# Sorted tokens in tiles that cross class borders, one expert per unit, tiles gathered by GpSimd

## What was changed

Classes are put in an order in which neighbours share an expert. The second part has 64 tiles of 128 sorted tokens that run on across the borders of classes, and 155 units (`NU = 2 * 64 + 28 - 1`), each of one tile and one expert. GpSimd gathers a tile with an indirect DMA by the row numbers that VectorE finds (`find_rows`), and each unit adds its weighted result into the tile's rows. The table with expert and tile of each unit is larger and takes more VectorE steps. A row now carries 8 weights, one for each expert (139 words for 133). The store of `no_row` is gone. The copy from PSUM of the turned tile moves from ScalarE to VectorE.

```diff
+NT = 64
+NU = 2 * NT + NC - 1
+LATE = NC
+AHEAD = 5
+ROW = TOK + 1                       # TOK = P + 2 + E
-XR = 8
-WR = 3
+XR = 24
+WR = 6
+HR = 4
+XN = 4
@@ sync engine
-            sp.dma_start(sorted_rows.rearrange("(c r) w -> r c w", r=REGION)[0:P],
-                         no_row[:, None, :].broadcast_to([P, NC, ROW])).then_inc(no_rows_stored, 16)
-            for n in range(NT):
-                if n >= XR:
-                    sp.wait_ge(o_stored[n % XR], 16 * (n // XR))
-                first = sp.value_load(tile_rows[0:1, 0, n:n + 1], min_val=0, max_val=NC * REGION - P)
-                sp.dma_start(xt[:, n % XR, :], sorted_rows[bass.ds(first, P), :]).then_inc(xt_loaded[n % XR], 16)
@@ gpsimd
-            for n in range(NT):
-                pool.wait_ge(o_step, OS * n + OS)
+            def load_tile(q):
+                if q % 16 == 0:
+                    pool.wait_ge(rows_known, q // 16 + 1)
+                if q >= XR:
+                    pool.wait_ge(xn_ready, q - XR + 1)
                 nc.gpsimd.indirect_dma_start(
-                    out=out_v, out_offset=bass.IndirectOffsetOnAxis(ap=xt[:, n % XR, TOK:TOK + 1].bitcast(I32), axis=0),
-                    in_=o_sb[:, n % XR, :], ...).then_inc(o_stored[n % XR], 16)
+                    out=rows[:, q + 1, :].bitcast(I32), out_offset=None, in_=sorted_rows.bitcast(I32),
+                    in_offset=bass.IndirectOffsetOnAxis(ap=row_of[:, q:q + 1], axis=0)).then_inc(tile_loaded[q % XR], 16)
+            def store_tile(q):
+                pool.wait_ge(o_added, min(2 * q + LATE + 1, NU))
+                nc.gpsimd.indirect_dma_start(
+                    out=out_v, out_offset=bass.IndirectOffsetOnAxis(ap=rows[:, q + 1, TOK:TOK + 1].bitcast(I32), axis=0),
+                    in_=rows[:, q + 1, 0:P], in_offset=None).then_inc(o_stored, 16)
+            pool.wait_ge(rows_sorted, 16 * N_GRAPHS)
+            first_store = 22
+            stored = 0
+            for q in range(NT):
+                load_tile(q)
+                if q >= first_store and (q - first_store) % 2 == 1:
+                    store_tile(stored)
+                    stored += 1
+            for q in range(stored, NT):
+                store_tile(q)
@@ scalar
+            for q in range(5):
+                normalise(q)
+            for n in range(NU):
                 gelu(n)                                  # 2 activations a unit, 4 a tile before
+                if n % 2 == 0 and n // 2 + 5 < NT:
+                    normalise(n // 2 + 5)
@@ vector: the table
+            def find_rows(c):
+                at = slot_no[:, 16 * c:16 * c + 16]
+                nc.vector.tensor_tensor(passed[:, :, :], at[:, :, None].broadcast_to([P, 16, NC]),
+                                        after[:, None, :].broadcast_to([P, 16, NC]), ALU.is_ge).then_inc(table_step, 1)
+                nc.vector.tensor_tensor(passed[:, :, :], passed[:, :, :], skip[:, None, :].broadcast_to([P, 16, NC]),
+                                        ALU.mult).then_inc(table_step, 1)
+                nc.vector.tensor_reduce(row_f[:, :], passed[:, :, :], AX_X, ALU.add).then_inc(table_step, 1)
+                nc.vector.tensor_tensor(row_of[:, 16 * c:16 * c + 16], at, row_f[:, :], ALU.add).then_inc(rows_known, 1)
+            for c in range(4):
+                find_rows(c)
...
+            nc.vector.tensor_tensor(units[:, :, :], unit_no[:, None, :].broadcast_to([P, E, UP]),
+                                    unit_at[:, :, None].broadcast_to([P, E, UP]), ALU.is_equal).then_inc(table_step, 1)
@@ vector: the units
+            def copy_xnT(q):
+                dve.wait_ge(xnT_done, q + 1)
+                nc.vector.tensor_copy(xnT[:, q + 1, :], q_ps[:, (q % 2) * 512:(q % 2) * 512 + P]).then_inc(xnT_ready, 1)
+            def combine(n, tile, cw):
                 dve.wait_ge(down_done, n + 1)
-                nc.vector.scalar_tensor_tensor(out=o_sb[:, n % XR, :], in0=at_ps[:, n % 2, 0:P], scalar=t[:, CWA:CWA + 1],
-                                               in1=t[:, 0:P], op0=ALU.mult, op1=ALU.add).then_inc(o_step, 1)
-                dve.wait_ge(o_step, OS * n + 1)
-                nc.vector.scalar_tensor_tensor(out=o_sb[:, n % XR, :], in0=at_ps[:, n % 2, P:2 * P],
-                                               scalar=t[:, CWB:CWB + 1], in1=o_sb[:, n % XR, :],
-                                               op0=ALU.mult, op1=ALU.add).then_inc(o_step, 1)
+                if n >= 1:
+                    dve.wait_ge(o_added, n)
+                o = rows[:, bass.ds(within(tile, NT), 1), 0:P].rearrange("n o d -> n (o d)")
+                nc.vector.scalar_tensor_tensor(out=o, in0=at_ps[:, n % 3, 0:P], scalar=rows_flat[:, bass.ds(cw + CW, 1)], in1=o,
+                                               op0=ALU.mult, op1=ALU.add).then_inc(o_added, 1)
+            for n in range(NU):
+                e, tile, cw = load_numbers(TAB_E + n + AHEAD, 3, UP)
+                if n + AHEAD < NU:
+                    copy_weights(n + AHEAD, e)
+                if n % 2 == 0 and n // 2 + 3 < NT:
+                    copy_xnT(n // 2 + 3)
+                combine(n, tile, cw)
@@ tensor: 15 small matmuls make the table, then
+            def up(n, tile):
+                pe.wait_ge(weights_ready, n + 1)
+                pe.wait_ge(xnT_ready, min(n // 2 + 1, NT))
+                if n >= 3:
+                    pe.wait_ge(hid_ready, n - 2)
+                for c in range(HC):
+                    last = nc.tensor.matmul(wh_ps[:, n % 3, c * P:(c + 1) * P], unit_w[:, n % WR, c * P:(c + 1) * P],
+                                            xnT[:, bass.ds(tile, 1), :], start=True, stop=True)
+                last.then_inc(up_done, 1)
+            for q in range(3):
+                turn(q)
+            pe.wait_ge(table_ready, 1)
+            tiles = load_numbers(TAB_TILE, 1)
+            up(0, tiles[0])
+            up(1, tiles[1])
+            for n in range(NU):
+                e, tile = load_numbers(TAB_E + n, TAB_TILE + 2 - TAB_E)
+                if n % 2 == 0 and n // 2 + 3 < NT:
+                    turn(n // 2 + 3)
+                if n + 2 < NU:
+                    up(n + 2, tile)
+                down(n, e)
```

More of the change, by code:

```diff
@@ L35 @@
 WB = 3
-BOUNDED = "the table holds numbers of experts, 0 to 7"
+BOUNDED = "the table holds numbers of experts (0 to 7), of tiles (0 to 64) and offsets made of both"
 EPS = 1e-5
@@ L116, in build @@
         rowinv = sb("rowinv", [P, GB])
[L117 removed]
+        rows = sb("rows", [P, N_GRAPHS + 1, ROW])
         logits = sb("logits", [P, N_GRAPHS, E])
@@ L123, in build @@
         top = sb("top", [P, GB, E])
+        key2 = sb("key2", [P, GB, E])
+        top2 = sb("top2", [P, GB, E])
+        weight = sb("weight", [P, GB, E])
         small = sb("small", [P, 16, GB])
@@ L132, in build @@
         count = sb("count", [P, NC])
-        tiles_i = sb("tiles_i", [P, NC], I32)
         cum = sb("cum", [P, 2, NC])
[L135 to L146, removed]
+        before = sb("before", [P, NC])
+        skip = sb("skip", [P, NC])
+        passed = sb("passed", [P, 16, NC])
+        row_f = sb("row_f", [P, 16])
+        row_of = sb("row_of", [P, NT], I32)
+        bounds = sb("bounds", [P, 2])
+        until = sb("until", [P, NC])
+        here = sb("here", [P, NC])
+        here_e = sb("here_e", [P, E, NC])
+        used = sb("used", [P, E])
+        used_before = sb("used_before", [P, E, E])
+        place_in = sb("place_in", [P, E])
+        used_total = sb("used_total", [P, 1], BF16)
+        unit_at = sb("unit_at", [P, E])
+        units = sb("units", [P, E, UP], BF16)
+        table = sb("table", [1, TAB], I32)
+        xn = sb("xn", [P, XN, P])
+        hid = sb("hid", [P, HR, HC, P])
         consts = sem("consts")
@@ L195, in build @@
         table_ready = sem("table_ready")
-        xt_loaded = [sem(f"xt_loaded{k}") for k in range(XR)]
+        starts_done = sem("starts_done")
+        rows_known = sem("rows_known")
+        tile_loaded = [sem(f"tile_loaded{k}") for k in range(XR)]
         xn_ready = sem("xn_ready")
@@ L204, in build @@
         down_done = sem("down_done")
-        o_step = sem("o_step")
-        o_stored = [sem(f"o_stored{k}") for k in range(XR)]
+        o_added = sem("o_added")
+        o_stored = sem("o_stored")
         LS = 4
@@ L516, in _ @@
[L516 to L520, removed]
+                if n >= HR:
+                    act.wait_ge(down_done, n - HR + 1)
+                for c in range(HC):
+                    last = nc.scalar.activation(hid[:, n % HR, c, :], wh_ps[:, n % 3, c * P:(c + 1) * P], ACT.Gelu,
+                                                bias=unit_w[:, n % WR, B1 + c:B1 + c + 1])
@@ L606, in of_x1 @@
                     dve.wait_ge(x1_ready, i + 1)
-                last = nc.vector.bn_stats(bn[:, k, :], rows[:, i * GB + k, 0:P])
+                last = nc.vector.bn_stats(bn[:, k, :], rows[:, 1 + i * GB + k, 0:P])
                 if k == GB - 1 and i + 4 >= NG:
```

(55 more changed lines are left out.)

266 lines of the change are left out of this document (115 added, 151 removed).

## The computation

```python
def gnn(h, adj, W, a):                          # h: 64 x 128 x 128
    Wh = h @ W
    e = leaky_relu((Wh @ a[:128])[:, :, None] + (Wh @ a[128:])[:, None, :], 0.2)
    return softmax(where(adj > 0, e, NEG_INF), axis=2) @ Wh

def ffn(x, gate_w, gate_b, W1, b1, W2, b2):     # E = 8 experts, D = 128, H = 256
    xf = x.reshape(-1, 128)                     # 8192 tokens
    probs = softmax(xf @ gate_w + gate_b)
    top2_vals, top2_idx = top_k(probs, 2)       # two experts of eight for each token
    cw = zeros((8192, 8)).at[arange(8192)[:, None], top2_idx].add(top2_vals)
    return sum(cw[:, e, None] * (gelu(xf @ W1[e] + b1[e]) @ W2[e] + b2[e]) for e in range(8))

x = x + gnn(layernorm(x), adj, W, a)
x = x + ffn(layernorm(x), ...)
```

## Where the time went without the edit

| what | before |
|---|---|
| median time, 3 runs | 406.56 us (404.39 to 409.12) |
| profiled execution: span | 403.0 us |
| TensorE matmul busy | 317.4 us (79%) |
| VectorE busy | 242.9 us (60%) |
| ScalarE busy | 244.7 us (61%) |
| GpSimd busy | 187.6 us (47%) |
| chain that ended last | PE 49%, POOL 18%, DVE 11%, issue 9%, DMA 6% |
| mean DMA rate | 69 GB/s |

### Its profile

The page is one execution under the profiler, slowest core; times in us unless marked ns, Lnnn a source line. Parts: engine busy times, 40 slices in busy tenths (PEclk is TensorE's granted clock), DMA queues, the critical chain, the costliest instruction groups (busy, mean ns, idle before and its releaser), DMA issues.

```text
span 403.0 us, 9305 instructions
## 1 busy us (share of the span) xinstructions
PE 317.4 (79%) x2354; PEld 284.4 (71%) x2362; DVE 242.9 (60%) x1003; ACT 244.7 (61%) x779; POOL 187.6 (47%) x204
## 2 busy tenths in 40 slices
PE   7496797798775572210999999999999999999990
PEld 4274675675653461100999999899999999999980
DVE  4226879789788687640266565555566565565550
ACT  3354576576574320001888788787787877888850
POOL 5701410276766578772144444444444444444441
PEclk9868789969896865555899999999999999999996
DMA  7943003246921111111112222222222212212100
GB/s 206 306 124 85 21 0 107 66 119 140 164 50 47 34 36 47 54 55 47 38 46 58 53 59 58 65 57 64 54 69 61 61 47 51 57 51 57 47 3 0
DMA packets 42231, 27.85 MB, mean 69 GB/s; under 512 B 5224, under 2 KB 40070, under 8 KB 42182
## 3 DMA queue, kind: packets, MB, share of 16 engines
q1 hardware_dynamic: 37222, 18.69, 19.8%
q0 software_dynamic: 4960, 8.58, 7.2%
HBM read 16.78 MB, written 12.23 MB: 72 GB/s over the span
## 4 chain that ended last, share of the span: by engine, by line
PE 49%; POOL 18%; DVE 11%; issue 9%; DMA 6%; ACT 3%; SPq 1%; POOLq 0%; ACTq 0%; DVEq 0%
PE at_ps L1149 20%; PE wh_ps L1128 17%; POOL sorted_rows L319 12%; POOL rstd L328 4%; PE at_ps L1147 3%; DMA xt<-sorted_rows 3%; PE q_ps L1118 2%; DMA out_x<-o_sb,xt 2%; PE wh_ps L1018 2%; DVE rows L587 2%; DVE bn L607 1%; DVE bn L615 1%; ACT wh L381 1%; DVE lrelu L560 1%; PE q_ps L1042 1%
## 5 line engine op out<-in xcount | busy, mean ns | idle before, releaser
L346 POOL DMA_INDIRECT out_x<-o_sb,xt x91 | 89.0, 978 | 121.1 <-DVE o_sb L951 119.8
L500 ACT ACTIVATE hid<-wh_ps,pair_w 128x128 f32<-128x128 f32 x364 | 103.6, 369 | 16.9 <-PE wh_ps L1128 16.8
L1149 PE MATMUL at_ps<-experts,hid 128*128 x728 | 111.4, 288 | 0.0
L1128 PE MATMUL wh_ps<-xnT,pair_w 128*128 128x128 f32 x728 | 98.8, 279 | 0.0
L1149 PEld LDWEIGHTS at_ps<-experts,hid 128*128 128x128 f32 x728 | 95.9, 192 | 2.6
L1128 PEld LDWEIGHTS wh_ps<-xnT,pair_w 128*128 128x128 f32 x728 | 90.0, 195 | 0.2
L319 POOL DMA_INDIRECT sorted_rows<-rows,pos x64 | 63.3, 989 | 33.6 <-issue 17.3
L961 DVE COPY pair_w<-experts 128x258 f32 x182 | 54.2, 298 | 31.0 <-issue 18.4
L948 DVE SCALAR_TENSOR_TENSOR o_sb<-at_ps,xt 128x128 f32<-128x128 f32 x91 | 31.9, 351 | 67.3 <-PE at_ps L1149 67.1
L509 ACT ACTIVATE xn<-xt 128x128 f32<-128x128 f32 x91 | 44.5, 489 | 29.5 <-DMA xt<-sorted_rows 29.2
L1147 PE MATMUL at_ps<-experts,ones_bf 65*128 x182 | 40.9, 225 | 2.1 <-ACT hid L500 2.0
(11 more groups left out here) (170 smaller groups left out, 390.0 us busy)
## 6 DMA issues: line engine op xcount, KB each, us to landing
xt<-sorted_rows SPq DMA_DIRECT2D x91, 66.5 KB
xin<-in_x SPq DMA_DIRECT2D x8, 512.0 KB, 4.6
adj_sb<-in_adj SPq DMA_DIRECT2D x8, 512.0 KB, 5.4
sorted_rows<-no_row SPq DMA_DIRECT2D x1, 1862.0 KB, 19.0
out_x<-o_sb,xt POOLq DMA_INDIRECT x91
experts<-in_L_ffn_W SPq DMA_DIRECT2D x1, 1024.0 KB, 6.8
experts<-in_L_ffn_W SPq DMA_DIRECT2D x2, 512.0 KB, 8.3
sorted_rows<-rows,pos POOLq DMA_INDIRECT x64
```

The source lines that it names most:

```text
L346: nc.gpsimd.indirect_dma_start(out=out_v, out_offset=bass.IndirectOffsetOnAxis(ap=xt[:, n % XR, TOK:TOK + 1].bitcast(I32), axis=0), in_=o_ ...
L500: last = nc.scalar.activation(hid[:, n % WR, q, :], wh_ps[:, n % WR, q * P:(q + 1) * P], ACT.Gelu, bias=pair_w[:, n % WR, k, B1 + c:B1 + c ...
L1128: last = nc.tensor.matmul(wh_ps[:, n % WR, q * P:(q + 1) * P], pair_w[:, n % WR, k, c * P:(c + 1) * P], xnT[:, n % 2, :], start=True, stop ...
L1149: last = nc.tensor.matmul(at_ps[:, n % 2, cols], hid[:, n % WR, k * HC + c, :], experts[:, bass.ds(e, 1), W2C + c * P:W2C + (c + 1) * P], ...
```

## Measured

New time over old: 1.068, so slower.

The changed kernel took 434.92 us (median, 432.78 to 435.63) beside 405.57 us before on the same chip: ratio 1.068, 95% interval 1.061 to 1.075. The forecast of 380 us, with a range to 394 us, was wrong in its direction. Its profiled execution has a span of 433.2 us, 30.2 us over the span before.

What follows compares the result with a forecast made beforehand. The prediction took TensorE's matmuls to bound the second part: 406.6 us before, less 32 us of TensorE work, plus 3 us of VectorE waits and 2 us of delay at the start, about 380 us, range 369 to 394 us.

Steps and rivals of the forecast that it cites:

- TensorE's matmuls for the bound after the change: Second part: TensorE runs without a gap from about 196 to 391 us, 2.12 us a tile, so it bounds the kernel.
- the term of 155 units of 0.95 us with 64 transposes, 161 us: Second part on TensorE: 147 + 14 = 161 us in place of 193 us for 91 tiles, removing 32 us.
- the register loads of VectorE: VectorE in the second part: register loads grow from two to six numbers, 0.19 us to 0.57 us for two units.
- 3 us for waits behind them: Second part: VectorE's 1.7 to 2.1 us against TensorE's 2.08 us for two units gives back 3 us in waits.
- The rival that was named: Second part: VectorE's register load, copy, wait and addition take 1.3 us a unit; about 420 us; any slower outcome 0.05.
- the sorted rows were gathered at once: Start of second part: GpSimd can gather directly when the last sorted rows land, 186.6 us; the first tile landed at 192.9 us.
- The 2 us set aside for this: Start of second part: net delay of 2 us, as rows land faster but the table comes perhaps 20 us after the last ranks.
- The longer table: Before the first tile: some 50 VectorE steps and 15 matmuls must be ready with it, perhaps 20 us after the last ranks.
- GpSimd's 128 indirect DMAs: GpSimd in the second part: 128 indirect DMAs at about 1 us each stay under TensorE's 161 us.

## Looking back

### Why the prediction was wrong

The main cause: in the changed kernel TensorE's instruction queue, not TensorE, sets the pace. The second part runs in 155 units, each one tile of 128 tokens times one expert. For each unit TensorE's queue executes the register load of two numbers (0.52 us), four register operations and the waits one after another, 1.43 us in all, while the matmuls of a unit need 1.04 us. With TensorE's two numbers as constants in the program (which leaves out the router's choice there, but none of the matmuls) the kernel fell from 434.9 to 395.1 us; with one more number loaded per unit and used (0.30 us as a record, 0.37 us in the pace) it rose to 491.8 us.

Point by point:

- The forecast took TensorE's matmuls for the bound after the change, since its chain ran without a gap before. That held before, but only just: in the kernel before, one more load per tile cost 0.14 us of 2.16 us and a second one 0.38 us, so by estimate the queue had 1.92 us of work for each tile of two experts. That tile took two loads of one number (0.30 us each) and six addresses. Two units of the changed kernel take two loads of two numbers (0.52 us each), the same six addresses for the second layer, and two new ones for the tile in the first layer: 2.86 us of queue. Over the whole second part 91 times 1.92 us, hidden behind 2.16 us of matmuls, became 155 times 1.43 us, more than the 1.04 us of matmuls in a unit.
- The step that failed is the term of 155 units of 0.95 us with 64 transposes, 161 us, taken as the pace of the second part, which was to remove 32 us. As engine work it is right: with no number loaded by VectorE or TensorE the unit took 1.04 us, 160.8 us from the first to the last second-layer matmul, and the kernel 374.9 us. As the pace it is wrong: 221.2 us were measured, 24.7 us more than before instead of 32 us less. The forecast had put TensorE's queue at nothing and given no reason.
- The forecast did count the register loads of VectorE (0.19 to 0.57 us for two units) and gave 3 us for waits behind them. That price came from idle time before the weight copies, 13.7 us for 71 tiles, and not from the loads. In the kernel before, a load of one number shows 0.31 us in VectorE's queue, and there were two per tile. In the changed kernel its load of three numbers takes 0.73 us in each unit, and its whole queue 1.17 us; that is the next bound, which held the kernel at 395 us when TensorE's loads were gone. While TensorE's queue is slower it costs nothing: with all of VectorE's numbers constant the time stayed at 433.5 us.
- The rival that was named, VectorE with its register load, copy, wait and addition at 1.3 us a unit and the kernel at 420 us, had the right kind of cost on the wrong engine. After the result I held it too, because the chain of waits names VectorE's load. Moving that load ahead of the wait changed nothing (435.0 us).
- The start: the sorted rows were gathered at once, as forecast, but five tiles were normalised ahead of the first GELU, and from the last sorting store to the first second-layer matmul it took 12.97 us, beside 11.71 us. The 2 us set aside for this fit. In the kernel that turned two tiles ahead of the first unit in place of three, and normalised fewer ahead of the first GELU, it took 11.3 us. The longer table was no bound: it was ready at 193.7 us and the first tile came at 195.5 us.
- GpSimd's 128 indirect DMAs stayed off the path, as forecast: 0.96 to 0.97 us each, while the kernel without loads of numbers on VectorE and TensorE ran at 374.9 us with all 128 of them.
- The first part stood 4.9 us later in the one trace of the changed kernel, but three kernels with the first part of before varied by 4.6 us there. This share stays open.

The profile of the changed kernel did hold a sign. The busy time of TensorE's weight loads in the window from 240 to 300 us was 57.25 of 60 us before, 47.30 us after, and 59.33 us with no loads of numbers, while matmul busy time stood at 59.18, 56.86 and 60.00 us. The Trainium skill, "Perfetto Trace Analysis", section "Identifying the Most-Contended Engine", says that matmul busy time is no good measure of how near TensorE is to its peak, and names the busy share of the weight loads, beside the arithmetic done, as what to use; the traces agree: that share fell from 95% to 79% while matmul busy time fell from 99% to 95%.

The gain that the change was made for can be had. Weights of both layers copied for each unit, so that TensorE loads one number and computes one address, two numbers loaded by VectorE, ScalarE copying the turned tile, and weights copied four units ahead: 382.4 us, 0.941 of the kernel before. With copies only three units ahead the same kernel stayed at 405.3 us, held by a ring of weight copy, first layer, second layer and addition, in which VectorE and TensorE waited for each other.

### What to carry to other kernels

Count each engine's queue apart from its work: every number loaded into a register, every run-time address and every wait stands in series there, and it is a bound of its own when its sum exceeds the engine's work per step. Splitting work into smaller steps divides the engine's work, but the queue's far less: here 2.16 us a tile became 1.04 us of matmuls a unit, while the queue's 1.92 us became 1.43 us. A gap that the profile calls "issue" ahead of the busiest engine's weight loads is a sign but no proof: TensorE had 20.1 us of such gaps and was the bound, VectorE had 59.8 us and was not. Make one side's numbers constant, or add one load whose value is used, and see which moves the time. Copying run-time weights into fixed buffers takes addresses out of TensorE's queue, but it needs enough buffers: 3 units ahead gave 1.26 us a unit, 4 ahead 1.09 us.

### What was not expected of the hardware

- A register load took 0.30 us for one number and 0.52 us for two on TensorE, and 0.31, 0.51 and 0.73 us for one, two and three on VectorE: by estimate about 0.1 us for the load and 0.21 us for each number in it.
- A register operation of TensorE's queue shows 0.05 to 0.06 us, but the next one starts 0.13 to 0.14 us after it.
- The same load cost 0.14 us a tile as the first one added to the kernel before and 0.38 us as the second: it was hidden as far as the queue had time to spare, and cost all of its time beyond that.
- GpSimd's last sorting stores stood up to 1.6 us apart while VectorE built the longer table (184.79, 186.37, 187.78 us), and 1.26 us apart before (180.51, 181.78, 183.04 us). That the table's operations cause it was not tested.
